# Reordered scores, half-precision rank matmuls and redistributed additions in a fused attention and expert kernel

## The edit

- In `slot2`, TensorE computes the scores of tiles 2 and 3, 4 and 5, ... together in the even slot, where before each slot had its own tile's.
- The beta additions of tiles 0 to 5 go from GpSimd to VectorE, in slots 0 to 5, behind `combine`.
- `member` and `below` become float16, and a float16 copy of `ones` is the stationary operand of the rank matmuls; the matmul of the carried counts stays float32.
- VectorE's `route_scores` stands ahead of the products of the queries and of the masked sums (`smat`) in `slot0`.
- x of tiles 2 and 3 is loaded behind the second piece of the first weights; its moments are taken ahead of the low parts of piece 3 and of the bias, and ScalarE's `norm(2)` stands ahead of `split_hi(4)` in slot 0.

```diff
@@ -202,7 +202,7 @@
         rwh, rwl = rw[:, :, 0:ROUTES], rw[:, :, ROUTES:2 * ROUTES]
         r_st = sb("r_st", [P, 2, 6])
         lane, step_i, step = sb("lane", [P, 1]), sb("step_i", [P, P], I32), sb("step", [P, P])
-        below, ones = sb("below", [P, P]), sb("ones", [P, P])
+        below, ones16, ones = sb("below", [P, P], F16), sb("ones16", [P, P], F16), sb("ones", [P, P])
         carry, carry_all = sb("carry", [P, EXPERTS]), sb("carry_all", [P, EXPERTS])
         a_mv, r_mv = (mvj[:, :, k, :] for k in range(2))
         (a_ve, r_ve), (a_rstd, r_rstd), (a_shift, r_shift) = ([w[:, :, k] for k in range(2)] for w in (vej, rj, sj))
@@ -249,7 +249,7 @@
         route_sc = raw[:, 1476:1636].rearrange("p (t n) -> p t n", n=ROUTES)
         top_v = raw[:, 1636:1764].rearrange("p (t n) -> p t n", n=8)
         picks = raw[:, 1764:2020].rearrange("p (k t e) -> p k t e", k=2, e=EXPERTS)
-        member = raw[:, 2020:2148].rearrange("p (t e) -> p t e", e=EXPERTS)
+        member = raw[:, 2020:2084].bitcast(F16).rearrange("p (t e) -> p t e", e=EXPERTS)
         place = raw[:, 2148:2276].rearrange("p (t e) -> p t e", e=EXPERTS)
         picked = raw[:, 2276:2532].rearrange("p (k t e) -> p k t e", k=2, e=EXPERTS)
 
@@ -521,8 +521,9 @@
             load(ctx_raw[:, 0, :], A["ctxT"][0], ctx_in[0])
             for i in range(4):
                 load(raw[:, W0_AT[i]:W0_AT[i + 1]], A["w_l0"][:, W0_AT[i]:W0_AT[i + 1]], w0_in[i])
+                if i == 1:
+                    load(x[:, 2:4, :], x_d[:, 2:4, :], x_in[1])
             load(bg_raw[:, :], A["bg"], const_in)
-            load(x[:, 2:4, :], x_d[:, 2:4, :], const_in)
             load(blockmask[:, :], A["blockmask"], const_in)
             load(ctx_raw[:, 1, :], A["ctxT"][1], ctx_in[1])
             load(raw[:, W0_AT[4]:], A["w_l0"][:, W0_AT[4]:], w0_in[4])
@@ -774,16 +775,17 @@
                                             ALU.mult, ALU.mult).then_inc(S2["shifted"], 1)
 
             def add_beta(t):
+                if t == BETA_REST[0]:
+                    pool.wait_ge(S2["beta"], t)
                 pool.wait_ge(xn_ready, LN_BASE[2] + t + 1)
                 nc.gpsimd.tensor_tensor(x[:, t, :], x[:, t, :], rows[:, 3, :], ALU.add).then_inc(S2["beta"], 1)
 
             def beta_tiles(slot):
 
                 first, last = BETA_REST
-                if slot <= first:
-                    return range(max(slot - 1, 0), slot)
-                done = first + 2 * max(slot - 1 - last, 0)
-                return range(min(done, slot - 1), min(done + 2 * (slot > last), slot, TILES))
+                if slot <= last:
+                    return range(0)
+                return range(min(first + 2 * (slot - 1 - last), slot - 1, TILES), min(first + 2 * (slot - last), slot, TILES))
 
             def add_delta(t):
                 pool.wait_ge(S2["beta"], t + 1)
@@ -901,6 +903,7 @@
                     nc.scalar.activation(vx[r][:, :, 0:P], PS[:, B_KV, D:2 * D].rearrange("p (c n) -> p c n", c=2),
                                          ACT.Copy).then_inc(S0["v_ready"], 1)
                 if s.is_at(0):
+                    norm(2)
                     split_hi(4)
                 if s.is_at(3):
                     act.wait_ge(router_in, 16 * KC)
@@ -916,7 +919,6 @@
                     nc.scalar.activation(rq, PS[:, B_Q, :], ACT.Relu).then_inc(S0["q_parts"], 1)
                 if s.is_at(0):
                     ctx_hi_step(act, 2, 0)
-                    norm(2)
                 if tile := s.tile(0):
                     t, r = tile
                     after(act, S0["g_psum"], t)
@@ -1212,6 +1214,7 @@
                     dve.wait_ge(late_in, 16 * 6)
                     dve.wait_ge(R["setup"], 4)
                     nc.vector.tensor_scalar(below[:, :], step[:, :], lane[:, 0:1], None, ALU.is_gt)
+                    nc.vector.tensor_copy(ones16[:, :], ones[:, :])
                     nc.vector.tensor_tensor(upto8[:, :, :], wide(iota8, 2, EXPERTS), wide(iota8, 1, EXPERTS), ALU.is_ge)
 
             def setup_late():
@@ -1247,11 +1250,12 @@
             split_w0(1)
             xT_lo_step(dve, 0, 1, 1, first_bank(1))
             split_w0(2)
-            split_w0(3)
-            dve.wait_ge(const_in, 16 * 3)
-            bias_parts(bg_raw[:, :], 2)
+            dve.wait_ge(x_in[1], 16)
             for t in range(2, 4):
                 moments(t)
+            split_w0(3)
+            dve.wait_ge(const_in, 16 * 2)
+            bias_parts(bg_raw[:, :], 2)
 
             def route_stats(u):
 
@@ -1373,6 +1377,8 @@
                     split_w0(4)
                 if tile := s.tile(-1):
                     attended(tile[0])
+                if tile := s.tile(-5):
+                    route_scores(tile[0])
                 if s.ring == 0 and s.tile(0):
 
                     after(dve, S0["q_parts"], s.pair)
@@ -1388,8 +1394,6 @@
                         last = nc.vector.tensor_tensor(smat[:, r, b, :], PS[:, B_S + b, 0:2 * VC], blockmask[:, :],
                                                        ALU.mult)
                     last.then_inc(S0["s_ready"], 1)
-                if tile := s.tile(-5):
-                    route_scores(tile[0])
                 if s.at % PER_BATCH == 1 and s.tile(-2 * PER_BATCH - 1):
                     places(s.at // PER_BATCH - 2)
                 if tile := s.tile(-2):
@@ -1398,7 +1402,7 @@
                 if s.is_at(0):
                     dve.wait_ge(w0_in[4], 32)
                 if s.is_at(2):
-                    dve.wait_ge(x_in[1], 16)
+                    dve.wait_ge(x_in[1], 16 * 2)
                 if tile := s.tile(4):
                     moments(tile[0])
                 if tile := s.tile(-5):
@@ -1800,6 +1804,9 @@
                     clip(tile[0])
                 if entered:
                     combine(entered[0])
+                if s.at < BETA_REST[0]:
+                    dve.wait_ge(xn_ready, LN_BASE[2] + s.at + 1)
+                    nc.vector.tensor_tensor(x[:, s.at, :], x[:, s.at, :], rows[:, 3, :], ALU.add).then_inc(S2["beta"], 1)
                 if leaving:
                     d_stats(leaving[0])
                 if entered:
@@ -1897,7 +1904,7 @@
                                      start=False, stop=False)
                 for t in range(PER_BATCH - 1):
                     last = nc.tensor.matmul(
-                        rank[:, t + 1:, :], ones[:, :],
+                        rank[:, t + 1:, :], ones16[:, :],
                         member[:, tiles.start + t:tiles.start + t + 1, :].to_broadcast([P, PER_BATCH - 1 - t, EXPERTS]),
                         start=False, stop=t == PER_BATCH - 2)
                 last.then_inc(R["rank_psum"], 1)
@@ -2342,8 +2349,11 @@
                 last.then_inc(S2["scores_psum"], 1)
 
             def slot2(s):
-                if tile := s.tile(0):
-                    scores(tile[0])
+                if s.at < 2:
+                    scores(s.at)
+                elif s.ring == 0 and s.tile(0):
+                    scores(s.at)
+                    scores(s.at + 1)
                 if s.is_at(0):
                     normed_T(2)
                 if s.ring == 1 and s.tile(1):
```

## The program it belongs to

```python
x = x + linear_attention(_layernorm(x), ctx_2048)     # feature map min(exp(x),1)+relu(x), gated
x = x + experts(_layernorm(x))                        # top 2 of 8 experts, plus a shared one
x = x + cross_attention(_layernorm(x), ctx_2048, mask)# delta = (delta-mu)/sqrt(var+eps)*gamma + beta
x = x + ffn(_layernorm(x))                            # 256 -> 1024, gelu, -> 256

# experts: which tokens go where
scores = xf @ gate_w.T
ew, ei = jax.lax.top_k(scores, 2)
# cross_attention: what the change touches
scores = jnp.clip(jnp.einsum('bhsd,bhtd->bhst', q, k) / scale, -50.0, 50.0)
scores = jnp.clip(jnp.where(attend, scores, -10000.0), -50.0, 50.0)
probs  = softmax(scores)
```

## The kernel as it stood

| | |
|---|---|
| time, median of 3 | 392.02 us (391.98 to 392.82) |
| profiled execution: its own time, span | 392.88 us, 391.0 us |
| granted TensorE clock, mean | 0.995 |
| busy: TensorE matmuls | 371.3 us (95%) |
| busy: VectorE | 292.0 us (75%) |
| busy: ScalarE | 244.3 us (62%) |
| busy: GpSimd | 225.2 us (58%) |
| chain that ended last: TensorE, GpSimd, VectorE | 55%, 16%, 15% |

### Its profile

How to read it: one execution, slowest core, us unless ns; L and a number is a source line. 1 busy time by engine, 2 the same in 40 slices (tenths; PEclk the granted TensorE clock), 3 DMA queues, 4 the chain that set the end, 5 groups by cost and what they waited for, 6 DMA issues and landing times.

```text
span 391.0 us, 10015 instructions
## 1 busy us (share of the span) xinstructions
PE 371.3 (95%) x3258; PEld 330.0 (84%) x3258; DVE 292.0 (75%) x836; ACT 244.3 (62%) x563; POOL 225.2 (58%) x376
## 2 busy tenths in 40 slices
PE   7799999998999999999999999899999989999996
PEld 6588788887878888999998999677777779999996
DVE  5689988988988879764544499877889895775533
ACT  4576776565544452367876887767777778644550
POOL 4455567378886674603441677688887876541100
PEclk9899999999999999999999999999999999999999
DMA  7661221131332245558884532121110000010111
GB/s 247 196 194 42 78 68 52 40 100 61 90 111 92 82 177 181 149 151 282 247 261 147 177 96 68 56 57 54 55 57 3 2 3 2 2 54 29 43 41 55
DMA packets 31188, 38.14 MB, mean 98 GB/s; under 512 B 4385, under 2 KB 28322, under 8 KB 31138
## 3 DMA queue, kind: packets, MB, share of 16 engines
q1 hardware_dynamic: 28066, 29.11, 24.4%
q0 software_dynamic: 3072, 8.39, 6.4%
HBM read 24.90 MB, written 12.58 MB: 96 GB/s over the span
## 4 chain that ended last, share of the span: by engine, by line
PE 55%; POOL 16%; DVE 15%; issue 8%; SPq 2%; DMA 2%; ACT 2%; POOLq 0%; ACTq 0%; DVEq 0%
PE PS L334 10%; PE PS L335 9%; PE PS L336 9%; PE PS L2262 8%; PE PS L2280 8%; POOL xs_rows L710 3%; POOL rj L769 2%; POOL rows_early L753 2%; SPq L516 2%; PE PS L2097 2%; POOL wfl L482 2%; PE PS L2000 2%; POOL sj L773 1%; POOL x L778 1%; PE PS L375 1%
## 5 line engine op out<-in xcount | busy, mean ns | idle before, releaser
L1101 ACT ACTIVATE arena_f<-PS,cols 128x256 f16<-128x256 f32 x64 | 26.5, 473 | 21.6 <-PE PS L2262 19.1
L334 PE MATMUL PS<-wfh,arena_r 128*128 x117 | 35.1, 300 | 2.3 <-DVE arena_r L1601 1.4
L334 PE MATMUL PS<-w0h,arena_r 128*128 128x256 f32 (+1 forms) x96 | 34.9, 363 | 0.4 <-POOL arena_r L434 0.2
L335 PE MATMUL PS<-wfl,arena_r 128*128 x117 | 33.0, 282 | 0.0
L336 PE MATMUL PS<-wfh,arena_r 128*128 x117 | 32.8, 280 | 0.0
L2262 PE MATMUL PS<-arena_r,w1h 128*128 128x256 f32 x128 | 31.2, 284 | 0.0
L335 PE MATMUL PS<-w0l,arena_r 128*128 128x256 f32 (+1 forms) x96 | 31.1, 324 | 0.0
L336 PE MATMUL PS<-w0h,arena_r 128*128 128x256 f32 (+1 forms) x96 | 31.0, 323 | 0.0
L2262 PE MATMUL PS<-arena_r,w1l 128*128 128x256 f32 x128 | 31.0, 283 | 0.0
L488 POOL TENSOR_TENSOR w1l<-raw,w1h 128x384 fp32r<-128x384 f32 (+1 forms) x14 | 12.7, 912 | 30.5 <-ACT w1h L474 30.3
L710 POOL DMA_INDIRECT xs_rows<-rows_early,posi x24 | 24.2, 1009 | 8.6 <-issue 6.4
(11 more groups left out here) (316 smaller groups left out, 1387.8 us busy)
## 6 DMA issues: line engine op xcount, KB each, us to landing
arena_f<-xs_rows SPq DMA_DIRECT2D x39, 128.0 KB, 2.6
ys_rows<-raw SPq DMA_DIRECT2D x19, 256.0 KB, 2.8
raw<-in_w_ffn SPq DMA_DIRECT2D x16, 241.0 KB, 2.6
raw<-in_w_l SPq DMA_DIRECT2D x12, 192.0 KB, 3.0
ctx_raw<-in_ctxT SPq DMA_DIRECT2D x16, 128.0 KB, 2.1
out<-arena_f SPq DMA_DIRECT2D x7, 256.0 KB, 2.1
raw<-in_w_l SPq DMA_DIRECT2D x5, 256.0 KB, 4.2
x<-in_x SPq DMA_DIRECT2D x1, 1280.0 KB, 6.3
```

Of the source, the lines that this page charges most:

```text
L334: nc.tensor.matmul(out_ap, lh, rh, start=first, stop=False)
L335: nc.tensor.matmul(out_ap, lh, rl, start=False, stop=False)
L1101: nc.scalar.activation(md16[:, g % 2, n, :], PS[:, M_H[n // 2], (n % 2) * D:(n % 2 + 1) * D], ACT.Gelu, bias=cols[:, 2 * KC + n:2 * KC + n ...
```

## A guess before measuring

TensorE was taken as the main limit, with a chain of other engines setting the time where the change acts. Gains of 0.7 + 0.3 + 0.7 + 1.3 = 3.0 us gave 389.0 us, range 386.6 to 391.4 us.

## Timing with the edit

Slower: a run takes 1.0% more time than it did.

| | before | whole change | whole change, measured again |
|---|---|---|---|
| median, us | 391.99 | 396.68 | 395.68 |
| lowest to highest, us | 391.42 to 392.82 | 392.78 to 400.03 | 392.57 to 397.43 |
| ratio to before, 95% interval | | 1.0105 [1.0067, 1.0143] | 1.0073 [1.0042, 1.0103] |

The change made the kernel slower by 3.6 to 4.7 us, where 3.0 us of gain were forecast. (The before of the second comparison stood at 392.11 us.) The ratios compare the means of executions and leave out the one of 400.03 us, a slow one. The executions spread over 7 us, and the mean granted clock goes with the time: those of the first comparison at 0.977 and 0.978 took 398.1 to 400.0 us, those at 0.994 to 0.996 took 392.8 to 394.9 us. The profiled execution of the first trace (394.03 us, span 392.2 us, clock 0.994) is one of the shorter ones, so it shows only part of the loss.

A forecast was written before the change was run, and what follows sets the result against it.

The forecast's parts named there:

- The start: Kernel start: third tile about 1.5 us earlier, first expert-weight load about a microsecond later; net gain 0.7 us.
- The router read: Near 95 us: earlier score read ends a TensorE wait, mostly lost behind GpSimd's chain to 116 us; 0.3 us gain.
- the 1.5 us: TensorE's wait for the router scores near 95 us, which the earlier read was to end.
- The ranks: Rank matmuls: halved passes save about 0.35 us in the last batch, as much in three earlier ones; 0.7 us.
- The cross attention: Early cross-attention slots: betas leave GpSimd; TensorE gives back only its gaps, about 0.2 us per slot pair; 1.3 us.
- The strongest rival: Later weight split and load shift first slots 1 us, VectorE's six additions lose the rest: 393.0 us; slower, chance 0.06.

## Review

### Why the prediction was wrong

The prediction said 389.0 us; the kernel took 396.68 us, and 395.68 us when measured once more, against 392.0 us. Its sum was 0.7 us at the start, 0.3 us at the router, 0.7 us by the ranks and 1.3 us in the cross attention.

**The main cause.** Three of the four parts, all in the first stage, cost time where gains were forecast: as the only change the earlier third tile made the kernel 0.9 us slower (392.68 us, ratio 1.0024 [1.0008, 1.0040]), the earlier router read 1.0 us (392.76 us, 1.0023 [1.0010, 1.0036]), the float16 ranks 1.3 us (393.14 us, 1.0042 [1.0019, 1.0065]). Only the cross attention gave what it should, 1.4 us (390.40 us, 0.9964 [0.9952, 0.9976]). These add to 1.8 us of loss; together they lose 3.6 to 4.7 us. At the start TensorE met other results of VectorE that were not ready. From 95 us on GpSimd's chain of scatters and splits stands behind both other parts: with the earlier router read TensorE waited for a VectorE product that ends 0.30 us behind a GpSimd split, and with the float16 ranks an earlier VectorE lengthened GpSimd's chain by 0.7 us.

**The start, 0.7 us of gain: wrong, 0.9 us of loss.** The earlier load did bring the norm forward by 1.8 us (13.18 for 14.96), and the prediction saw that the expert weights' load would come a microsecond later (their split at 17.82 for 16.59). The failing step is the net of the two: it counted what the earlier norm ends and gave the waits behind the moved work too little. With this part alone TensorE's wait of 1.7 us became three of 0.76, 0.86 and 1.43 us, since VectorE's bias stands behind the moved moments and the next slots behind the later split; a fourth, of 0.74 us, is for a weight piece whose load now stands behind that of x. The first scatter began at 82.45 us, for 80.54 us before; a stretch at half clock lies ahead of it in both traces. Half clock is not the reason for the loss: among executions at a mean clock of 0.999 or 1.000 those with this part alone took 392.5 us (median of five), those of the kernel before beside them 391.5 us (of 17).

**The router read, 0.3 us of gain: wrong, 1.0 us of loss.** That most of the 1.5 us would be lost behind GpSimd was right. The step that failed was to let 0.3 us remain, as if nothing could be worse than the ended wait: with this part alone it came back as waits of 0.55 and 0.98 us (0.68 and 1.29 us in the whole change), and behind them the granted clock fell to half near 100 us in every trace with this part, and in none without it. GpSimd's last split of the stage began 1.0 us later than with the old read. With this part alone all ten executions had a mean clock of 0.990 to 0.996, so what the waits cost without the clock is not known.

**The ranks, 0.7 us of gain: wrong, 1.3 us of loss.** The halved passes of the last batch bring TensorE 0.69 us ahead, by the trace. That this is the forecast total is luck: 0.35 us was meant for the last batch and as much for the three earlier ones, which gave nothing (0.02 us at the next scatter). The failing step was that these passes lie on the path. The scatters behind them start at the same times with either ranks; what the blocks wait for is the end of the scatters, and that came 0.69 us later, so the gain was gone when the blocks began. A VectorE product of 0.68 us had moved from just behind a scatter's start to just ahead of it, and the scatter took 1.33 us in place of 0.96 us; another took 1.25 us. Behind the blocks a gather and a statistic of GpSimd are held up in the same way (1.30 for 0.95 us, 0.57 for 0.26 us). There the loss arises: the stretch from the first gather to the first scores of the cross attention is 0.8 us longer (21.5 for 20.7 us). That all of it comes from such instructions is not shown: one trace with these ranks has none of them held up there and still took 21.2 us. With only the ranks put back to float32 the rest of the change took 393.57 us, the lowest of the four such kernels.

The Trainium skill (SBUF — State Buffer, Who interferes with whom) says that a VectorE instruction with two inputs in SBUF contends with a GpSimd instruction that reads SBUF, and that the order of issue decides which of them is blocked. The traces agree where a product that begins 0.71 us behind a GpSimd split ends 0.30 us after it (0.83 us for 0.43 us), and where a scatter that begins 0.19 us behind a VectorE product takes 0.37 us more. They differ where a product that begins 0.20 us or 0.49 us ahead of a split is held up to its end all the same, and where a product that begins 0.27 us behind a scatter takes its usual 0.68 us; there the measurement decides.

**The cross attention, 1.3 us of gain: right.** It gave 1.4 us, and the stretch from the first scores to the last layer is 1.5 us shorter in the trace with this part alone (76.43 for 77.96 us). The betas take 0.42 us each on VectorE, and none is stretched. Whether the paired scores add or take something was not measured apart.

**The strongest rival.** The prediction's strongest case for a slower kernel had the weights' later split and load shift the first slots by 1 us, which is near what the start cost (0.9 us). Its other half, VectorE's additions eating the rest in the cross attention, did not happen. Even so its 393.0 us was 2.7 to 3.7 us short.

**Adding the parts: wrong, as far as the noise lets one say.** Between the sum of the parts and the whole lie 1.8 to 2.9 us by medians. By the ratios the parts add to 1.0053 and the whole stands at 1.0105 and, measured again, at 1.0073; the second lies within the intervals. But the four kernels with three of the parts also took 1.0 to 2.2 us more than their parts add to. A trace of the whole change that took 397.43 us shows one place: TensorE waits 2.2 us for the blocks' first rows and then has half clock for the first stretch of the blocks, and leaves them 5.4 us behind the kernel before, having entered 1.1 us behind. That the clock falls because of the longer waits is not shown: with only the start put back TensorE waited 2.3 us there and kept the full clock. Nor is the clock all of it: with only the router read put back two executions at a mean clock of 0.999 and 1.000 took 395.0 and 394.7 us, about 2 us more than their parts add to; with only the ranks put back executions at 0.987 took 393.5 to 394.4 us, and one at 1.000 took 393.7 us. What of the excess is clock and what is waiting stays open.

The range ended at 391.4 us and slower had a chance of 0.06. Three steps of four counted waits or work of the busiest engine as time saved, in a stage where other engines' results came later; that called for a range that reached past the time before.

### What to carry to other kernels

A wait of the busiest engine is worth its length only if the engine that ends it, and the next few it depends on, would be ahead as well: follow the chain of the slow engine (here GpSimd's scatters, one after the other) and ask whether the edit moves its end. When VectorE and GpSimd share a stage, an earlier VectorE is a change to GpSimd too: look for instructions of both that begin within a few tenths of a microsecond of each other, since here a product that came 0.45 us earlier lengthened a scatter by 0.37 us. Measure the parts alone: here one good part of four was hidden under three that each lost about a microsecond.

### What the runs showed of the hardware

- A VectorE product of 0.43 us took 1.70 and 2.00 us beside a split of GpSimd, ending each time 0.30 us after it. In the other direction GpSimd's indirect DMAs took 1.25 to 1.42 us for 0.96 us, and a statistic of one column 0.45 to 0.57 us for 0.26 us.
- In the whole change TensorE's granted clock fell to half behind two gaps of 0.68 and 1.29 us near 98 and 99 us. It did not behind the one gap of 1.49 us near 94 us that the kernel before has there, nor behind gaps of 1.5 and 0.7 us near 93 and 98 us with the float16 ranks alone.
- The same gap can be followed by either clock: behind TensorE's wait of 1.7 us near 15 us the clock fell to half in the trace of the kernel before, and stayed full in four other kernels with that start and that wait.
- A kernel can get a wider spread from a change: 5.9 us from lowest to highest with it (nine executions, without the one of 400.03 us), 1.4 us before (ten).
